# Chunked stages around masked products, a split-fp16 head mix with a GpSimd tree, and doubled q and k

### What is the reference?

```python
# layer 0: two masked, column-normalised products (f32 adjacency), each with layer norm and relu
x = x + L0(h, adj)
# layer 1, the head mix: 16 heads, summed over heads, then the third product
node = h @ W1                                   # (2048, 16)
hw = jnp.einsum('nc,kcf->nkf', h, W2)           # (2048, 16, 128)
y = jnp.einsum('nk,nkf->nf', node, hw)
x = x + relu(adj @ y + node @ b)
# layer 2: two steps of R @ Xf (fourth and fifth product) and of top-p attention
q = X @ W1.T @ W2.T; k = X @ W3.T               # width 64
probs = softmax(q @ k.T); A = nucleus(probs, 0.9); A = A / A.sum(-1)
Xf = R @ Xf; Xa = A @ Xa
Z = Z + Xf @ U1[n].T + Xa @ U2[n].T
x = x + layernorm(X + Z) * ln_g + ln_b
# layer 3: weights(adj) @ (h @ W + B), weights made from exp(-2 (1/adj - 1)^2) where adj < 1
x = x + where(adj < 1, exp(-2 * (1/adj - 1)**2), 0) @ (h @ W + B)
```

### What was edited?

- Between the second product and the head mix, and around the third, fourth and fifth products, copies, turns and norms go in four chunks of four blocks with a semaphore count for each; ScalarE applies part of the norms (`scaled`), VectorE the rest.
- The head mix multiplies in split fp16 (three fp16 products in place of one in f32). Each of VectorE's eight operations adds one of its heads to one that ScalarE has scaled, and GpSimd adds the eight sums in a tree of three additions.
- The third product waits for each block of `y` by itself.
- The turn of `h2` and the products for q and k are issued inside the fourth product, in the other half of PSUM, and their copies between ScalarE's weight operations.
- q and k are written twice, to partitions 0 to 63 and 64 to 127; the logits of neighbouring 512-column chunks use the one and the other.
- ScalarE's second norm near the end (`ln6`) moves behind one turn and one mix.

The diff, cut to its core:

```diff
+HK = KM // 2
+TURNS = (0, 3, 1, 2)
...
-        w2mix = tail
-        head_sum = s1[:, KM * D:KM * D + 2 * D].rearrange("p (s c) -> p s c", s=2)
-        heads = s1[:, 0:KM * D].rearrange("p (s k c) -> p s k c", s=2, k=KM // 2)
+        w2raw = rawT0
+        w2pair = s1[:, NB * D:2 * NB * D].bitcast(F16).rearrange("p (a c) -> p a c", a=2)
+        h1pair = flat(pa).bitcast(F16).rearrange("p (c a n) -> p c a n", c=NCH, a=2)
+        heads = s1[:, 0:KM * D].rearrange("p (s k c) -> p s k c", s=2, k=HK)
+        partial = rawT0.rearrange("p (s k c) -> p s k c", s=2, k=HK)
...
-        w3aT = wbuf[:, 192:256]
-        wq = wbuf[:, 256:320]
+        wq, w3aT = sb("wq", [P, 2 * DA])[:, :], sb("wk", [P, 2 * DA])[:, :]
...
-        qT, kT = s1[0:DA, 0:N], s1[0:DA, N:2 * N]
+        qT, kT = s1[:, 0:N], s1[:, N:2 * N]
...
+            for b in range(NB):
+                terms = partial[:, b % 2, :, :]
+                pool.wait_ge(sg("mix_used"), (b + 1) * HK)
+                nc.gpsimd.tensor_tensor(terms[:, 0:4, :], terms[:, 0:4, :], terms[:, 4:8, :], ALU.add).then_inc(
+                    sg("y_four"), 1)
+                pool.wait_ge(sg("y_four"), b + 1)
+                nc.gpsimd.tensor_tensor(terms[:, 0:2, :], terms[:, 0:2, :], terms[:, 2:4, :], ALU.add).then_inc(
+                    sg("y_two"), 1)
+                pool.wait_ge(sg("y_two"), b + 1)
+                nc.gpsimd.tensor_tensor(zb[:, b, :], terms[:, 0, :], terms[:, 1, :], ALU.add).then_inc(sg("y"), 1)
...
-            copy(arena[:, 0:N], ps[:, 0:N], "raw2")
...
+            act.wait_ge(sg("w2_in"), 16)
+            nc.scalar.activation(w2pair[:, 0, :], w2raw, ACT.Copy, scale=V_SCALE).then_inc(sg("w2_high"), 1)
+            for c in range(NCH):
+                bank = slice(c * CH, (c + 1) * CH)
+                copy(arena[:, bank], ps[:, bank], "raw2", c + 1)
+            scaled(pa, pa, range(4, NB), "ln2", ACT.Identity, range(NB))
+            scaled(xb, pa, range(12, NB), "ln3", ACT.Relu, range(NB))
+            for i, c in enumerate(TURNS):
+                bank = slice(c * CH, (c + 1) * CH)
+                copy(flat(pb)[:, bank], ps[:, bank], "h1T", i + 1)
+                nc.scalar.activation(h1pair[:, c, 0, :], ps[:, bank], ACT.Copy,
+                                     scale=V_SCALE).then_inc(sg("h1_high"), 1)
             copy(w1b, ps[:, N:N + D], "w1b")
-            copy(node, ps[:, N + CH:N + CH + NB * KM].rearrange("p (b k) -> p b k", b=NB), "node")
...
+            act.wait_ge(sg("node"), 1)
+            nc.scalar.activation(node, ps[:, N + CH:N + CH + NB * KM].rearrange("p (b k) -> p b k", b=NB), ACT.Copy,
+                                 scale=1.0 / (V_SCALE * V_SCALE)).then_inc(sg("node_out"), 1)
+            for b in range(NB):
+                act.wait_ge(sg("mix_mm"), b + 1)
+                if b >= 2:
+                    act.wait_ge(sg("mix_used"), (b - 1) * HK)
+                for k in range(HK):
+                    o = b % 2 * N + (HK + k) * D
+                    nc.scalar.activation(heads[:, b % 2, k, :], ps[:, o:o + D], ACT.Copy,
+                                         scale=node[:, b, HK + k:HK + k + 1]).then_inc(sg("mix_scaled"), 1)
             for s in range(3):
                 act.wait_ge(sg(f"adjT_in{s}"), 16 * slot_uses(s))
             make_weights("raw3")
+            nc.scalar.preload_act_table(ACT.Sqrt)
             for c in range(NCH):
                 bank = slice(c * CH, (c + 1) * CH)
                 act.wait_ge(sg("raw3"), c + 1)
                 nc.scalar.activation(s1[:, bank], ps[:, bank], ACT.Relu).then_inc(sg("raw3_out"), 1)
-            copy(wq, ps[:, 7 * CH:7 * CH + DA], "wq")
...
+            scaled(xb, pa, range(8, NB), "ln4", ACT.Relu, range(NB))
+            copy(wq[:, 0:DA], ps[:, 7 * CH:7 * CH + DA], "wq")
+            copy(wq[:, DA:2 * DA], ps[:, 7 * CH:7 * CH + DA], "wq")
+            make_weights("raw4", (lambda: copy(rawT, ps[:, N:2 * N], "xaT"),
+                                  lambda: copy(qT, ps[:, N:2 * N], "qT"),
+                                  lambda: copy(kT, ps[:, N:2 * N], "kT")))
             for c in range(NCH):
                 copy(rawT[:, c * CH:(c + 1) * CH], ps[:, c * CH:(c + 1) * CH], "raw4", c + 1)
-            copy(tail, ps[:, 0:N], "xaT")
...
+            make_weights("raw5", (lambda: copy(xfT, ps[:, N:2 * N], "xf1T"),),
+                         lambda: copy(xa2T, ps[:, 0:N], "raw5", NCH))
...
-                    scaled(xb, pa, range(FRONT), "ln6", ACT.Relu)
                     turned(NG - 1, 3)
                     mixed(NG - 1, 2)
+                    scaled(xb, pa, range(FRONT), "ln6", ACT.Relu)
                     mixed(NG - 1, 3)
...
+            def turn_h1(c):
+                if c == 3:
+                    pe.wait_ge(sg("ln_done"), done_before["ln3"] + 4)
+                else:
+                    pe.wait_ge(sg("h1"), c + 1)
+                for b in range(4 * c, 4 * c + 4):
+                    mm = nc.tensor.transpose(ps[:, b * P:(b + 1) * P], pa[:, b, :], ident[:, :])
+                mm.then_inc(sg("h1T"), 1)
+            def nodes(i):
+                pe.wait_ge(sg("h1T_out"), i + 1)
+                for b in range(4 * TURNS[i], 4 * TURNS[i] + 4):
+                    mm = nc.tensor.matmul(ps[:, N + CH + b * KM:N + CH + (b + 1) * KM],
+                                          flat(pb)[:, b * P:(b + 1) * P], w1mix, start=True, stop=True)
+                return mm
             pe.wait_ge(sg("w1_in"), 16 * 3)
+            turn_h1(TURNS[0])
             nc.tensor.matmul(ps[:, N:N + D], w1mixT, bmix, start=True, stop=True).then_inc(sg("w1b"), 1)
-            pe.wait_ge(sg("h1T_out"), 1)
...
+            for i in range(1, NCH):
+                turn_h1(TURNS[i])
+                nodes(i - 1)
+            nodes(NCH - 1).then_inc(sg("node"), 1)
             pe.wait_ge(sg("w1b_out"), 1)
             pe.wait_ge(sg("node_out"), 1)
-            pe.wait_ge(sg("w2_in"), 16)
+            pe.wait_ge(sg("w2_low"), 1)
+            pe.wait_ge(sg("h1_low"), NCH)
             for b in range(NB):
                 if b >= 2:
-                    pe.wait_ge(sg("mix_used"), b - 1)
-                    pe.wait_ge(sg("mix_scaled"), b - 1)
+                    pe.wait_ge(sg("mix_used"), (b - 1) * HK)
+                    pe.wait_ge(sg("mix_scaled"), (b - 1) * HK)
+                at = slice(b % 4 * P, (b % 4 + 1) * P)
                 for c in range(NCH):
                     o = (b % 2 * NCH + c) * CH
-                    mm = nc.tensor.matmul(ps[:, o:o + CH], flat(pb)[:, b * P:(b + 1) * P],
-                                          w2mix[:, c * CH:(c + 1) * CH], start=True, stop=True)
+                    for a in range(2):
+                        nc.tensor.matmul(ps[:, o:o + CH], h1pair[:, b // 4, 0, at],
+                                         w2pair[:, a, c * CH:(c + 1) * CH], start=a == 0, stop=False)
+                for c in range(NCH):
+                    o = (b % 2 * NCH + c) * CH
+                    mm = nc.tensor.matmul(ps[:, o:o + CH], h1pair[:, b // 4, 1, at],
+                                          w2pair[:, 0, c * CH:(c + 1) * CH], start=False, stop=True)
                 mm.then_inc(sg("mix_mm"), 1)
-            pe.wait_ge(sg("mix_used"), NB)
+            pe.wait_ge(sg("mix_used"), (NB - 1) * HK)
             for c in range(NCH):
                 nc.tensor.matmul(ps[:, c * CH:(c + 1) * CH], w1b, flat(pb)[:, c * CH:(c + 1) * CH],
                                  start=True, stop=False)
-            pe.wait_ge(sg("y"), 1)
             for s in range(3):
                 pe.wait_ge(sg(f"adjT_in{s}"), 16 * (NB // 3 + (s < NB % 3)))
-            product(zb, "raw3", first=False)
+            for j in range(NB):
+                pe.wait_ge(sg("y"), j + 1)
+                for c in range(NCH):
+                    mm = nc.tensor.matmul(ps[:, c * CH:(c + 1) * CH], zb[:, j, :], dist[:, j, c * CH:(c + 1) * CH],
+                                          start=False, stop=j == NB - 1)
+                    if j == NB - 1:
+                        mm.then_inc(sg("raw3"), 1)
             turn_back(blocks(s1[:, 0:N]), "raw3", "prod3")
-            pe.wait_ge(sg("w3_in"), 16 * 7)
-            pe.wait_ge(sg("x2"), 1)
+            pe.wait_ge(sg("w3_in"), 16 * 8)
+            pe.wait_ge(sg("x2"), NCH)
             nc.tensor.matmul(ps[:, 7 * CH:7 * CH + DA], w1a, w2aT, start=True, stop=True).then_inc(sg("wq"), 1)
-            pe.wait_ge(sg("h2"), 1)
...
+            def project(w, name):
                 for c in range(NCH):
-                    mm = nc.tensor.matmul(ps[0:DA, c * CH:(c + 1) * CH], w, tail[:, c * CH:(c + 1) * CH],
+                    mm = nc.tensor.matmul(ps[:, N + c * CH:N + (c + 1) * CH], w, rawT[:, c * CH:(c + 1) * CH],
                                           start=True, stop=True)
                 mm.then_inc(sg(name), 1)
-                pe.wait_ge(sg(name + "_out"), 1)
...
+            for j in range(NB):
+                if j < 8:
```

(167 more changed lines are left out.)

129 lines of the change are left out of this document (30 added, 99 removed).

### Where does the old version spend its time?

One profiled execution on the slowest core, in us unless ns is written; L12 is line 12 of the kernel. 1 busy time (PEld: TensorE's weight loads), 2 busy tenths in 40 slices (PEclk: granted clock), 3 DMA queues, 4 the chain that ended last, 5 costly groups with the idle time before them and its releaser, 6 DMA issues.

```text
span 1486.3 us, 12317 instructions
## 1 busy us (share of the span) xinstructions
PE 975.2 (66%) x3752; PEld 577.5 (39%) x3752; DVE 1091.4 (73%) x2100; ACT 576.6 (39%) x636; POOL 0.9 (0%) x9
## 2 busy tenths in 40 slices
PE   2678768727669688998635646366862746453698
PEld 1233454322224234444214444356420625343664
DVE  7699983265787685463899999994489999989620
ACT  3500100003345564541464646442344564732510
POOL 0000000000000000000000000000000000000000
PEclk9989889958979889996557768688655778677799
DMA  6765000380002212120000000000000000021521
GB/s 241 275 240 198 23 1 1 128 352 1 0 0 85 98 57 85 53 83 34 0 0 1 1 1 1 1 1 1 4 0 0 1 1 1 1 72 42 227 85 29
DMA packets 18678, 89.97 MB, mean 61 GB/s; under 512 B 2400, under 2 KB 7744, under 8 KB 8256
## 3 DMA queue, kind: packets, MB, share of 16 engines
q1 hardware_dynamic: 18624, 89.31, 15.9%
HBM read 71.48 MB, written 17.83 MB: 60 GB/s over the span
## 4 chain that ended last, share of the span: by engine, by line
DVE 52%; PE 25%; issue 7%; ACT 6%; DVEq 6%; DMA 3%; SPq 0%; ACTq 0%
DVE matrix_parts L1234 10%; DVE matrix_parts L1324 5%; PE ps L778 5%; DVE matrix_parts L1311 4%; PE ps L615 4%; PE ps L919 4%; DVE matrix_parts L1156 3%; PE ps L606 3%; DVE matrix_parts L1375 3%; PE ps L806 3%; DVE zb L1114 3%; DVE s L1036 2%; DVEq L1123 2%; DVE arena L990 2%; DMA arena<-in_adj 2%
## 5 line engine op out<-in xcount | busy, mean ns | idle before, releaser
L796 PE MATMUL ps<-ident,matrix_parts 128*128 128x128 f32 x512 | 79.4, 322 | 208.1 <-DVE matrix_parts L1375 166.5
L778 PE MATMUL ps<-s 64*128 64x512 f32 x256 | 169.3, 822 | 54.1 <-ACT matrix_parts L487 45.4
L1234 DVE SCALAR_TENSOR_TENSOR matrix_parts<-matrix_parts 128x2048 f16<-128x2048 f32 x78 | 179.3, 2349 | 2.8 <-issue 0.8
L796 PEld LDWEIGHTS ps<-ident,matrix_parts 128*128 128x128 f32 x512 | 71.6, 169 | 225.2 <-issue 117.8
L496 ACT ACTIVATE matrix_parts<-ps 128x2048 f32<-128x2048 f32 x32 | 59.9, 1875 | 179.5 <-PE ps L796 179.5
L778 PEld LDWEIGHTS ps<-s 64*128 64x128 f32 x256 | 62.2, 253 | 146.5 <-issue 75.1
L514 ACT ACTIVATE matrix_parts<-matrix_parts 128x2048 f16<-128x2048 f32 x50 | 100.1, 2002 | 48.0 <-DVE matrix_parts L1184 23.7
L1156 DVE TENSOR_REDUCE matrix_parts<-ps 128x1 f32<-128x2048 f32 x32 | 73.2, 2289 | 56.8 <-PE ps L778 56.5
L606 PE MATMUL ps<-matrix_parts,s 128*128 (+1 forms) x384 | 91.2, 396 | 20.0 <-DVE matrix_parts L1040 15.1
L487 ACT ACTIVATE matrix_parts<-ps,matrix_parts 128x2048 f32<-128x2048 f32 x32 | 62.9, 1965 | 106.5 <-DVE matrix_parts L1156 106.5
L385 ACT ACTIVATE arena<-ps 128x512 f32<-128x512 f32 (+3 forms) x22 | 23.8, 1101 | 199.6 <-PE ps L649 93.3
(11 more groups left out here) (287 smaller groups left out, 1549.9 us busy)
## 6 DMA issues: line engine op xcount, KB each, us to landing
arena<-in_adj SPq DMA_DIRECT2D x32, 1024.0 KB, 4.8
matrix_parts<-in_adjT SPq DMA_DIRECT2D x16, 1024.0 KB, 7.2
matrix_parts<-layer_weights SPq DMA_DIRECT2D x16, 1024.0 KB, 5.4
layer_weights<-arena SPq DMA_DIRECT2D x8, 1024.0 KB, 3.8
layer_weights<-zb SPq DMA_DIRECT2D x5, 1024.0 KB, 3.8
layer_weights<-s SPq DMA_DIRECT2D x3, 1024.0 KB, 3.8
arena<-in_W SPq DMA_DIRECT2D x1, 1024.0 KB, 9.9
out<-zb SPq DMA_DIRECT2D x4, 256.0 KB, 2.8
```

Source lines behind the costliest of these rows:

```text
L778: mm = nc.tensor.matmul(ps[:, o:o + CH], qT[:, (g * GRP + u) * P:(g * GRP + u + 1) * P], kT[:, c * CH:(c + 1) * CH], start=True, stop=True)
L796: mm = nc.tensor.transpose(ps[:, o:o + P], ebuf[:, g % 2, u, j * P:(j + 1) * P], ident[:, :])
L1234: v.scalar_tensor_tensor(out=unread[u], in0=e, scalar=cand_f[p][:, u:u + 1], in1=e, op0=ALU.is_gt, op1=ALU.mult, accum_out=mass[p][:, u:u ...
```

### How fast was the old version?

| | |
|---|---|
| time, median of 3 (lowest, highest) | 1481.36 us (1477.03, 1488.88) |
| profiled execution: time, span | 1488.41 us, 1486.3 us |
| busy PE, weight load, VectorE | 975.2 us (66%), 577.5 us (39%), 1091.4 us (73%) |
| busy ScalarE, GpSimd | 576.6 us (39%), 0.9 us |
| mean granted TensorE clock | 0.799 |
| chain that ended last, by engine | DVE 52%, PE 25%, issue 7%, ACT 6%, DVEq 6%, DMA 3% |

### What happened to the run time?

The kernel now needs 7.2% less time.

The changed kernel takes 1374.65 us (1373.62 to 1375.91) beside 1483.92 us for the kernel before on the same chips (1477.03 to 1488.88): ratio 0.9277, 95% interval 0.925 to 0.9304. Its profiled span is 1371.5 us, mean granted clock 0.822.

The account below looks back on a forecast made before the run. Where the change acts, no single engine was taken to bound the kernel, but a line of stages with one engine working while others wait. Terms -13 -53 +4.5 -14 -26 -3 = -104 gave 1377 us from 1481.4, range 1350 to 1412.

Parts of the forecast that it names:

- The head mix: Head mix stage of 108.1 us for 16 blocks: 54 us in all after the change, 53 less.
- the head start that ScalarE loses: Weights after the head mix: ScalarE no longer starts ahead on them, which gives 4.5 us back.
- the pace of 3.3 us a block: Head mix: estimated time of the slowest among products, ScalarE, VectorE and GpSimd's tree on neighbouring blocks; no row priced the tree.
- the chained sums and the reduction: Head mix before: 6.8 us a block because VectorE's chained sums and a long reduction follow one another.
- Between the second product and the head mix: Stretch from 284.3 to 335.4 us: chunks of four blocks take off 13 us, VectorE's own work remaining the limit.
- the second turn and the node products: Ahead of the head mix: these now overlap and give most of the 13 us taken off that stretch.
- q and k inside the fourth product: Serial turn, q, k and copies in the 25 us behind the fourth product: net 14 us less up to the logits.
- The first steps: Fourth product: most of the 25 us behind it moves inside, and the product grows by some 7 us.
- The logits on two halves of the rows: Attention, where VectorE waits 56.5 us for logits: neighbouring products overlap in part, 26 us less.
- 5 slots in place of 8: Logits in attention: each product is two passes and neighbours overlap in part, so about 5 slots instead of 8.
- The norm moved near the end: Near the end of the kernel: the moved normalisation gives 3 us.

### Why was the prediction right, and where its terms missed?

The forecast was 1377 us, a sum of -104; measured were 1374.65 us, 109.3 less than the kernel before on the same chips (114.8 between the two profiled spans). The main cause is the head mix. In the chain of waits its stage fell from 108.1 to 53.7 us, 54.4 of the 114.8. That the sum fits this closely is in part luck, for its misses go both ways: the head mix gave 5.9 us more than forecast, the stretch from the fourth product to the later logits 5.9 less, and what the forecast gave nothing or too little for, at both ends and around the third product, comes to 11 us of the 114.8.

- **The head mix: right mechanism, size missed by 6 us, cause incomplete.** The forecast was 48.5 us net: 53 from sums that no longer wait for one another, less 4.5 for the head start that ScalarE loses on the weights of the last layer. Measured were 54.4. The step that missed is the pace of 3.3 us a block for the slowest engine, an estimate because nothing priced GpSimd's tree. The tree took 2.46 us a block and TensorE's fp16 products set the pace at 2.76 us a block; with the filling and draining of the line 16 blocks took 48.4 us, 3.0 each. The lost head start, from ScalarE's last scaling to VectorE's first weight operation, is 5.3 us (366.97 to 372.25), near the 4.5.
- **What in the head mix gave it.** The forecast named the chained sums and the reduction. That was a part. With nothing changed in the kernel before but its two hardware loops written out, the whole kernel took 1464.29 us (ratio 0.9875, 0.985 to 0.9899) and this stage 89.3 us: 18.8 us came from the loops' registers, in wait counts and addresses, 0.49 to 0.60 us a step of VectorE's sums in place of 0.39, which the forecast did not see although the chain of before shows the register rows between the sums. With chained sums put back into the changed kernel, its fp16 products kept, the stage took 87.9 us: only 1.4 us less than with f32 products and written-out loops, so independent sums with the tree are worth 34.2 us. They need both helpers: with the changed kernel's products in f32 the stage was 64.9 us and the kernel 1386.81, with GpSimd's three additions moved to VectorE 66.5 us and 1393.77.
- **Between the second product and the head mix: right total, wrong place.** Forecast 13 us, measured 12.5 (51.1 to 38.6). The forecast put most of it down to the second turn and the node products, which would overlap. In the chain that part, from the turn to the head mix, shrank only from 13.2 us (322.27 to 335.43) to 11.5 (307.05 to 318.56). The copy and the turn behind the second product gave 4.9 us, 5.4 (284.29 to 289.67) against 0.5 (279.96 to 280.44), since all but their last chunk now lie inside the product; VectorE's stretch with the two norms gave 6.0, 32.6 against 26.6. That the total fits is luck. The rows before, then after:

```profile
289.67 2.30 DVE pa L1093
...
322.27 3.69 PE ps L592 x16
```

```profile
281.05 0.52 DVE pa L1212 x2
...
307.05 1.09 PE ps L750 x4
```

- **q and k inside the fourth product: right in kind, size missed, 14 us forecast to the logits and 8.1 measured** from the start of the fourth product to VectorE's scaling ahead of the later logits. With q and k put behind the product again the kernel took 1391.11 us, 16.5 more. The first steps came as forecast: the product grew by 8.0 us (57.6 to 65.6), and from its end to the next weights it is 2.0 us in place of 24.9, net 15. The step that missed comes behind them. From those weights to the scaling it is 81.8 us in place of 75.0, so what was moved into the fifth product was not free. ScalarE takes a copy there ahead of its next weight operation and waits 11.4 us for TensorE's turn; VectorE closes the first tile 23.0 us after its weights began (516.64 to 539.66), in place of 15.9 (606.60 to 622.51). This is read from the chain of the changed kernel, and no run takes that copy out:

```profile
516.64 17.43 PE ps L843 x40
534.08 1.76 PE ps L623 x16
...
537.74 1.90 ACT zb L434
539.66 2.30 DVE zb L1118
```

  Another 3.7 us came from the stretch ahead, from the start of the third product to the start of the fourth, to which the forecast gave nothing. At the end of the stretch the logits are not what is waited for: VectorE first waits for the last tile of weights to land in HBM, this row and the next in the chain of the changed kernel:

```profile
583.24 3.84 DMA layer_weights<-zb
587.16 2.30 DVE zb L1298
```

- **The logits on two halves of the rows: right total, one step wrong.** Forecast 26 us, measured 25.7 in attention; with all logits on one half the kernel took 1399.15 us, 24.5 more than the changed kernel, and VectorE waited 56.6 us for logits in place of 32.6. The forecast counted two slots for each of a tile's four products (each has two records in the trace) and let only neighbours overlap, 5 slots in place of 8. The traces show more: one tile's four products take 2.04 us (at 611.30) in place of 3.64, both at a granted clock of 1.00, so 4.5 slots. The 3.62 us at 603.14 in place of 7.19 look like more, but the granted clock was 0.55 there and 0.50 before; at equal clock they come to the same 0.55 of the time. The chain before has:

```profile
665.54 7.19 PE ps L778 x8
...
1076.24 3.64 PE ps L778 x8
```

  Weight loads come in pairs, 0.43 us apart, where before there was one (the changed kernel's timeline):

```profile
949.53 2.85 PE L865 MATMUL ps<-s 64*128 64x512 f32 x12 [0.78 <-ACT s L402]
...
950.03 0.22 PEld L865 LDWEIGHTS ps<-s 64*128 64x128 f32 x2 [0.21 <-issue]
950.46 0.22 PEld L865 LDWEIGHTS ps<-s 64*128 64x128 f32 x2 [0.21 <-issue]
```

  The Trainium skill, in TensorE: Matmul & The Clock Gate, Part 3: Packing small matmuls — row/col tiling, says that matmuls with short K in different row groups run concurrently in the array. The traces agree: a factor of 1.8 for two groups of 64 rows, in f32. The total came out as forecast in spite of the wrong step: the products for the logits lost 89 us of busy time (169.3 to 80.1), but VectorE's wait for them only 23.9, so most of what the faster tiles save was hidden behind VectorE before too. How 26 us follow from 5 slots the forecast does not say (3/8 of 56.5 us are 21), so the close fit is in part luck.
- **The norm moved near the end: 3 us forecast, 6.0 measured.** No run takes the move back. In two other kernels with the changed code the same stretch took 108.3 and 108.5 us, where some turns ran 3.65 us in place of 1.94, and in the kernel before with its head mix loops written out 111.0 in place of 112.2. So between 2.5 and 6.1 us belong to the changed code there.
- **Not forecast: the second product ended 4.3 us earlier.** The product itself took 44.6 us before and 44.3 after; it began 4.1 us earlier, at 235.66 in place of 239.73. TensorE's code ahead of it is the same, but from 176 to 188 us the granted clock was 0.57 before and 1.00 after: a turn there took 3.09 us before and 1.98 after. The kernel before with its head mix loops written out had 1.00 there and began the product at 238.72; kernels with the changed code began it between 235.58 and 238.33. So this is not shown to be the change's. The profiled execution of the kernel before took 1488.41 us, 4.5 more than the median, which is most of the way from the 109.3 us of the medians to the 114.8 us of the spans.

### What carries over to other kernels?

A long stage in which every engine is half busy is priced by the step from one block to the next in the chain, and each piece of that step, the sequencer's rows too, is asked for its owner: here a third of the gain in the stage (18.8 of 54.4 us) was only the registers of a loop. Work moved into a product is not free either: a copy that ScalarE comes to first, and for which it has to wait, holds up the weights behind it, here by about 7 us. Once the chain is gone, the next limit stands close by (2.46, 2.8 and 2.2 us a block on GpSimd, TensorE and the readers of PSUM), so halving one engine's work pays only if the others are near the new pace. Products with K of 64 that are waited for are worth doubling onto the other half of the rows, but the gain is that wait, 24 us, not the 89 us of busy time that left TensorE.

### What did the runs show of the hardware?

- GpSimd's f32 `tensor_tensor` on 128 partitions took 1270, 728 and 456 ns for 512, 256 and 128 elements, about 2.1 ns an element and 0.19 us beside it; VectorE took 0.69 us for the 512. VectorE's own operations did not become longer next to it: 344 ns each, and 343 with GpSimd's additions moved to VectorE. The Trainium skill, in GPSIMD Engine Reference, 3.1 Elementwise — side-by-side cycle accounting, states 4497 ns for an f32 `tensor_tensor` addition of 2048 elements and 2293 ns on VectorE. That would be 2.2 ns an element, an estimate from its figure; these rows agree, with 2.1 ns, and GpSimd 1.8 times as long as VectorE at 512.
- A step of VectorE's chained sums, an operation of 0.36 us and the wait for it, took 0.49 to 0.60 us where its wait count and addresses came from loop registers, and 0.39 with constants.
- f32 products with K of 64 on different halves of the rows ran together: four of them, each two records in the trace, took 2.04 us in place of 3.64 at full clock, 0.56 of the time.
